# Seven half products instead of eight: the up and down products of a quantized FFN in pairs of token tiles

**Profile.** The page is one execution under the profiler, slowest core; times in us unless marked ns, Lnnn a source line. Parts: engine busy times, 40 slices in busy tenths (PEclk is TensorE's granted clock), DMA queues, the critical chain, the costliest instruction groups (busy, mean ns, idle before and its releaser), DMA issues.

```text
span 1126.2 us, 13772 instructions; the slowest of 8 cores (1110.2 to 1126.2 us)
## 1 busy us (share of the span) xinstructions
PE 1066.5 (95%) x5414; PEld 501.2 (45%) x5414; DVE 622.6 (55%) x1133; ACT 500.0 (44%) x603; POOL 205.2 (18%) x132
## 2 busy tenths in 40 slices
PE   4899889999999989979799999999999999999998
PEld 2344445554445444434344444444444444444443
DVE  4526556566576567746554744844744744744411
ACT  3435777878888837656422222222222222222110
POOL 0000002023433500554321021021021021011010
PEclk9999999999999999989999999999999999999999
DMA  8996998799979956799952352352352352341140
GB/s 271 299 315 227 331 331 284 253 325 296 320 255 321 307 172 197 179 209 213 204 129 57 66 122 56 67 122 46 76 122 50 72 122 47 67 94 44 51 112 38
DMA packets 202320, 193.39 MB, mean 172 GB/s; under 512 B 169872, under 2 KB 173968, under 8 KB 194832
## 3 DMA queue, kind: packets, MB, share of 16 engines
q1 hardware_dynamic: 179584, 162.10, 53.0%
q10 hardware_dynamic: 22672, 30.41, 9.3%
HBM read 142.16 MB, written 29.36 MB: 152 GB/s over the span
## 4 chain that ended last, share of the span: by engine, by line
PE 70%; DMA 10%; ACT 8%; DVE 7%; issue 3%; POOL 1%; ACTq 0%; SPq 0%; DVEq 0%; POOLq 0%
PE ps L613 34%; PE ps L604 20%; PE ps L433 12%; DMA wst<-wdT 5%; DMA wst<-wuT 4%; ACT ek L1284 2%; POOL wst L1443 1%; PE ps L460 1%; DMA wst<-wgT 1%; ACT wg L1243 1%; DVE nm L870 1%; DVE lg L863 1%; ACT wst L1228 1%; ACT wd L1243 1%; DVE bnst L823 1%
## 5 line engine op out<-in xcount | busy, mean ns | idle before, releaser
L613 PE MATMUL ps<-wg,aqT 128*128 128x512 fp8e4 x1024 | 246.7, 385 | 16.7 <-ACT silu L1395 14.6
L613 PE MATMUL ps<-wu,aqT 128*128 128x512 fp8e4 x1024 | 242.4, 380 | 0.1
L1395 ACT ACTIVATE silu<-ps,l 128x512 f32<-128x512 f32 x128 | 87.7, 685 | 306.4 <-PE ps L613 292.5
L1131 DVE SCALAR_TENSOR_TENSOR hmid<-ps,l,silu 128x512 f32<-128x512 f32 x128 | 95.8, 748 | 142.7 <-PE ps L613 101.0
L613 PEld LDWEIGHTS ps<-wg,aqT 128*128 128x128 bf16 x1024 | 99.1, 99 | 131.4 <-ACT silu L1395 16.6
L613 PEld LDWEIGHTS ps<-wu,aqT 128*128 128x128 bf16 x1024 | 100.4, 98 | 122.4 <-issue 2.2
L1455 POOL TENSOR_SCALAR hmid<-hmid,hsc 128x1024 f32<-128x1024 f32 x64 | 71.9, 1142 | 303.9 <-DVE hsc L1150 303.9
L433 PE MATMUL ps<-wck,xT 128*128 128x512 bf16 x512 | 117.1, 383 | 5.5 <-ACT vst L1304 5.5
L1443 POOL TENSOR_SCALAR wst<-wst,msum 128x2048 f32<-128x2048 f32 x42 | 83.2, 1983 | 185.8 <-DMA wst<-wuT 86.2
L1117 DVE SCALAR_TENSOR_TENSOR xr<-ps,hsc,xr 128x512 f32<-128x512 f32 x32 | 24.0, 751 | 166.8 <-PE ps L604 166.8
L433 PE MATMUL ps<-wv,xT 128*128 128x512 bf16 x448 | 106.2, 393 | 1.3 <-DVE wcq L883 1.3
(11 more groups left out here) (111 smaller groups left out, 1089.1 us busy)
## 6 DMA issues: line engine op xcount, KB each, us to landing
wst<-wuT SPq DMA_DIRECT2D x26, 1024.0 KB, 14.5
wst<-wgT SPq DMA_DIRECT2D x26, 1024.0 KB, 10.0
wst<-wdT ACTq DMA_DIRECT2D x19, 1024.0 KB, 8.4
xr<-x_own SPq DMA_DIRECT2D x32, 512.0 KB, 8.8
s_hq<-hqs SPq DMA_DIRECT2D x32, 512.0 KB, 4.6
wst<-wdT SPq DMA_DIRECT2D x13, 1024.0 KB, 10.1
xr<-x_oth SPq DMA_DIRECT2D x16, 512.0 KB, 12.0
y<-xr SPq DMA_DIRECT2D x16, 512.0 KB, 3.3
```

Of the source, the lines that this page charges most:

```text
L613: pe.put(e.matmul(out, a[:, c * 128:c * 128 + 128], w8[:, c * DI + 512 * oc:c * DI + 512 * oc + 512], start=(c == 0), stop=(c == CH - 1)), ...
L1131: v.put(e.scalar_tensor_tensor(hmid[:, 512 * oc:512 * oc + 512], U[oc % 2], l2[:, s + 6:s + 7], silu[:, (oc % 2) * 512:(oc % 2) * 512 + 51 ...
L1395: a.put(e.activation(silu[:, (oc % 2) * 512:(oc % 2) * 512 + 512], G[oc % 2], ACTF.Silu, bias=0.0, scale=l2[:, s + 5:s + 6]), "silu")
```

**Old kernel.**

| | us |
|---|---|
| kernel before, median of 3 runs | 1134.46 (1132.58 to 1138.94) |
| the profiled execution, its own time | 1127.74 |
| its span, slowest core | 1126.2 |
| TensorE matmul busy | 1066.5 (95%) |
| VectorE busy | 622.6 (55%) |
| ScalarE busy | 500.0 (44%) |
| GpSimd busy | 205.2 (18%) |

**Reference program.**

```python
def _weight_quant(w):                       # ternary: -1, 0, 1 times one scale
    scale = 1.0 / jnp.clip(jnp.mean(jnp.abs(w)), 1e-05)
    return jnp.clip(jnp.round(w * scale), -1.0, 1.0) / scale
def _act_quant(x):                          # whole numbers of -127..127 times a scale per row
    scale = 127.0 / jnp.clip(jnp.max(jnp.abs(x), axis=-1, keepdims=True), 1e-05)
    return jnp.clip(jnp.round(x * scale), -128.0, 127.0) / scale
def _bitlinear(x, w):
    return jnp.einsum('bsi,oi->bso', _act_quant(x), _weight_quant(w))
# x: (4, 4096, 1024); the FFN's inner width is 4096
x = x + attn(_layernorm(x))                 # softmax features of q and k, linear attention, 16 heads
h = _layernorm(x)
out = x + _bitlinear(silu(_bitlinear(h, w_gate)) * _bitlinear(h, w_up), w_down)
```

**Patch.** The change leaves tiles 0 to 3 as they were, but for where some pieces stand. Tiles 4 to 15 go in six pairs. The quantized activations of a pair (2 x 128 tokens) and a weight block are each cut in 2 x 2 blocks, and the 2 x 2 product of blocks is made by Strassen's scheme in Winograd's form, with seven block products and sums instead of eight products. All operands are small whole numbers (activations now in fp16, weights and their sums in fp8), so the sums are exact. An up group is seven products of four matmuls, a down stage seven of 16; the gate products stay as they are. GpSimd makes 24 blocks of weight sums once, which are kept in DRAM (`s_t`) and streamed into a ring of four SBUF slots; one sum per block stands in place in the weights (`t1u`, `t1d`). VectorE and GpSimd make the sums of activations and add up the results; ScalarE copies some banks to SBUF. The multiplication by silu goes from VectorE to GpSimd (`h_mul`). The residual rows x2 are stored to DRAM (`s_x2`) after the layer norm and loaded again for the output. The down products of a pair stand one pair late, behind the up and gate products of the next pair; the down products of tiles 1 to 3 follow the first pair's groups.

```diff
+    def up_block(r, g, c):
+        return wu8[...].rearrange("p (j i) -> p j i", i=DI)[
+            :, 4 * r:4 * r + 4, 512 * (2 * g + c):512 * (2 * g + c) + 512]
+    def down_block(r, q, c):
+        return wd8[...].rearrange("p (j i) -> p j i", i=D)[
+            :, 16 * r + 4 * q:16 * r + 4 * q + 4, 512 * c:512 * c + 512]
+    def quad(buf, o=0):
+        return buf[:, o:o + 2048].rearrange("p (j i) -> p j i", i=512)
...
+        def group(p, g):
+            n, a = 4 * (p - FP) + g, 2 * p
+            a1, b1, more, m = a + 2, a + 3, p < LP, p - FP - 2
+            pe.wait_ge("silu", 31 + 4 * n)
+            pe.wait_ge("aqT", a + 1)
+            half(a, 2 * g, G[0], wg8, "G")
+            if n:
+                pe.wait_ge("uC12", n)
+            else:
+                pe.wait_ge("h", 31)
+            up(A(0, 0), B(0, g, 0), U[0], "uP1")
+            if n:
+                pe.wait_ge("uC21", n)
+            else:
+                pe.wait_ge("h", 32)
+            pe.wait_ge("aqS", 4 * (p - FP) + 2)
+            up(As(2), Ts("uP6", n + 1), U[1], "uP6")
+            if more and g == 0:
+                if m >= 0:
+                    pe.wait_ge("vC21", m + 1)
+                else:
+                    pe.wait_ge("y", 2 if p == FP else 8)
+                ctx(a1, 0, KB[1])
+            if more and g == 3:
+                pe.wait_ge("cm", 3 * a1 + 2)
+                ctx(b1, 1, KB[2])
+            pe.wait_ge("silu", 32 + 4 * n)
+            if m >= 0:
+                pe.wait_ge("vC22", m + 1)
+                pe.wait_ge("vS7", m + 1)
+            pe.wait_ge("aqT", a + 2)
+            half(a + 1, 2 * g + 1, G[1], wg8, "G")
+            pe.wait_ge("uS1", n + 1)
+            up(A(0, 1), B(1, g, 0), U[0], "uP2")
+            pe.wait_ge("uS16", n + 1)
+            pe.wait_ge("t1u", g + 1)
+            up(As(1), B(0, g, 1), U[1], "uP5")
+            if more and g == 0:
+                if m >= 0:
+                    pe.wait_ge("vC12", m + 1)
+                ctx(a1, 1, KB[2])
+            if more and g == 2:
+                pe.wait_ge("cm", 3 * a1 + 3)
+                ctx(b1, 0, KB[1])
+            if more and g == 3:
+                pe.wait_ge("cm", 3 * b1 + 1)
+                ctx(b1, 2, KB[1])
+                aq_transposes(a1)
+            pe.wait_ge("silu", 33 + 4 * n)
+            half(a, 2 * g + 1, G[0], wg8, "G")
+            if n:
+                pe.wait_ge("uC22", n)
+                pe.wait_ge("uS7", n)
+            else:
+                pe.wait_ge("cm", 3 * 5 + 3)
+            pe.wait_ge("aqS", 4 * (p - FP) + 4)
+            up(As(3), Ts("uP7", n + 1), KB[0], "uP7")
+            pe.wait_ge("uC11", n + 1)
+            up(As(4), B(1, g, 1), U[0], "uP3")
+            if more and g == 0:
+                pe.wait_ge("cm", 3 * a1 + 1)
+                ctx(a1, 2, KB[1])
+            pe.wait_ge("silu", 34 + 4 * n)
+            half(a + 1, 2 * g, G[1], wg8, "G")
+            pe.wait_ge("uQ", n + 1)
+            up(A(1, 1), Ts("uP4", n + 1), U[1], "uP4")
+        def down_pair(m):
+            p = m + FP
+            a = 2 * p
+            L, X = down_lhs(p)
+            def full(lhs, r, h, out, done):
+                for c in range(16):
+                    o = (16 * r + c) * D + 512 * h
+                    pe.put(e.matmul(out, lhs[:, c * 128:c * 128 + 128],
+                                    wd8[:, o:o + 512], start=c == 0,
+                                    stop=c == 15), done if c == 15 else None)
+            def sums(lhs, out, done):
+                for q in range(4):
+                    t = Ts(done, 4 * m + q + 1)
+                    for c in range(4):
+                        k = 4 * q + c
+                        pe.put(e.matmul(out, lhs[:, k * 128:k * 128 + 128], t(c),
+                                        start=k == 0, stop=k == 15),
+                               done if c == 3 else None)
+            if m:
+                pe.wait_ge("vC21", m)
+            if p + 1 < LP:
+                pe.wait_ge("cm", 3 * (a + 5) + 3)
+            pe.wait_ge(*back_done(a, 0))
+            full(L[0], 0, 0, KB[1], "vP1")
+            if p < LP:
+                pe.wait_ge("silu", 48 + 16 * (m + 1))
+            else:
+                pe.wait_ge("vC22", m)
+                pe.wait_ge("vS7", m)
+            pe.wait_ge("vS3", m + 1)
+            sums(L[2], G[1], "vP7")
+            pe.wait_ge(*back_done(a, 1))
+            pe.wait_ge("vS1", m + 1)
+            full(L[1], 1, 0, KB[1], "vP2")
+            if m:
+                pe.wait_ge("vC12", m)
+            pe.wait_ge("vS2", m + 1)
+            sums(L[0], KB[2], "vP6")
+            pe.wait_ge("t1d", 4)
+            pe.wait_ge("vX", m + 1)
+            pe.wait_ge("vC11", m + 1)
+            full(X, 0, 1, KB[1], "vP5")
+            if p + 1 < LP:
+                aq_transposes(a + 5)
+            pe.wait_ge("vS4", m + 1)
+            pe.wait_ge("vS16", m + 1)
+            full(L[1], 1, 1, KB[2], "vP3")
+            pe.wait_ge(*back_done(a + 1, 1))
+            pe.wait_ge("vQ", m + 1)
+            sums(L[3], KB[1], "vP4")
+        for p in range(FP, LP + 1):
+            for g in range(4):
+                group(p, g)
+            if p == FP:
+                down(1, 0)
+                down(1, 1)
+                down(2, 0)
+                aq_transposes(2 * p + 3)
+                down(2, 1)
+                down(3, 0)
+                down(3, 1)
+            else:
+                down_pair(p - FP - 1)
+        down_pair(LP - FP)
...
+        def spill(t):
+            sp.wait_ge("x2", 3 * t + 3)
+            load(spilled(t)[0], x2_rows(t), xf(t))
+        def load_xy(t):
+            sp.wait_ge("XH", TKV)
+            if t >= 2:
+                sp.wait_ge(*y_done(t - 2))
+            sp.wait_ge(*spilled(t))
+            load(xy_done(t)[0], xy(t), x2_rows(t))
...
+        def aq_sums(p):
+            a11, a12, a21, a22 = (aqT[:, 512 * k:512 * k + 512]
+                                  for k in range(4))
+            s1, s2, s3, s4 = (aqS[:, 512 * k:512 * k + 512] for k in range(4))
+            k = 4 * (p - FP)
+            v.wait_ge("aqT", 2 * p + 2)
+            v.wait_ge("dH1", 48)
+            add(s1, a21, a22, "aqS")
+            v.wait_ge("aqS", k + 1)
+            add(s2, s1, a11, "aqS", ALU.subtract)
+            add(s3, a11, a21, "aqS", ALU.subtract)
+            v.wait_ge("aqS", k + 2)
+            add(s4, a12, s2, "aqS", ALU.subtract)
...
+        def sums_X(m):
+            p = m + FP
+            L, X = down_lhs(p)
+            if m:
+                v.wait_ge("vP5", m)
+            v.wait_ge("down", 8)
+            for r in range(2):
+                for h in range(2):
+                    v.wait_ge(*back_done(2 * p + r, h))
+            if p == LP:
+                v.wait_ge("G", 32 + 16 * (LP - FP + 1))
+            add(X[...], L[2], L[3], "vX")
+            v.wait_ge("vX", m + 1)
+            add(L[2], L[0], L[2], "vS3", ALU.subtract)
...
+        def group(p, g, background):
+            n, a, b = 4 * (p - FP) + g, 2 * p, 2 * p + 1
+            c0, c1, c2 = D * g, D * g + 512, D * g + 1024
+            if g:
+                row_max(p, g - 1, 1)
+            v.wait_ge("uR", n)
+            if p > FP + 1:
+                v.wait_ge("vR", p - FP - 1)
+            v.wait_ge("uP6", n + 1)
+            v.wait_ge("uS1", n + 1)
+            add(S16[...], U[1], S1[...], "uS16")
+            background[0]()
+            if p == FP:
+                v.wait_ge(*out_done(3, g))
+                v.wait_ge("unit", NU)
+            else:
+                v.wait_ge(*out_done(a - 2, g))
+                v.wait_ge(*out_done(b - 2, g))
+            v.wait_ge("uP2", n + 1)
+            add(hm(a, c0, c1), U[0], S1[...], "uC11")
+            v.wait_ge("uS16", n + 1)
+            v.wait_ge("uP5", n + 1)
+            add(SQ[...], U[1], S16[...], "uQ")
+            background[1]()
+            v.wait_ge("uQ", n + 1)
+            v.wait_ge("uS7", n + 1)
+            v.wait_ge("uP7", n + 1)
+            add(hm(b, c1, c2), KB[0], SQ[...], "uC22")
+            v.wait_ge("uP3", n + 1)
+            add(hm(a, c1, c2), U[0], SQ[...], "uC12")
+            background[2]()
+            v.wait_ge("uR", n + 1)
+            v.wait_ge("uP4", n + 1)
+            add(hm(b, c0, c1), U[1], SC[...], "uC21")
+            row_max(p, g, 0)
...
+            v.wait_ge("vP1", m + 1)
+            v.wait_ge("vX", m + 1)
+            add(L[0], X[...], L[0], "vS2", ALU.subtract)
+            if p < LP:
+                next_b(p + 1)
+            for t in (a, b):
+                k = y_scale(t)
+            v.after("dve", k)
+            v.wait_ge("vS1", m + 1)
+            v.wait_ge("vP2", m + 1)
+            v.wait_ge("vy", 4 * m)
+            add(SC[...], b11, S1[...], "vC11")
+            v.wait_ge("vC11", m + 1)
+            y(a, 0, SC[...])
+            v.wait_ge("vS2", m + 1)
+            add(L[1], L[1], L[0], "vS4", ALU.subtract)
+            v.wait_ge("vP6", 4 * m + 4)
```

(174 more changed lines are left out.)

582 lines of the change are left out of this document (457 added, 125 removed).

**Forecast.** The prediction took TensorE to bound the kernel where the change acts. From 1134.5 us it took 42 for removed matmuls and added 9 for the pairs, 5 for the end and 7 for the first tiles: about 1113, range 1098 to 1135.

**Outcome.** Change in run time: +6.9%.

The changed kernel takes 1213.95 us (median of 4 runs, 1205.5 to 1221.43) where the kernel before took 1135.72 in the same comparison. The ratio is 1.0687, 95% interval 1.0608 to 1.0765: about 78 us slower. Forecast was 1113. The chip has a second, slower state with a lower granted clock, and all times and ratios here are of executions in the faster one.

A forecast was written before the change was run, and what follows sets the result against it.

The forecast's parts named there:

- 192 matmuls, 42 us, all on the path: Six pairs: seven products for eight remove 192 up and down matmuls at 0.219 us each, 42 us off TensorE's path.
- 1 to 2 us a pair of waiting: In the pairs: VectorE's work fits but some banks come free late; 1 to 2 us a pair, 9 us in all.
- VectorE's new work: In each pair: fewer multiplications, more additions and activation sums take VectorE from 47 to 63 to 66 us of some 78.
- The way named as the strongest to the other side: VectorE and GpSimd chains hold TensorE back 2 us in each of 24 groups: 48 us, about 1152 us; chance of slower 0.15.
- The first tiles lose about 7 us: First tiles: DMA queues are already full, and spilled rows and weight sums join them, costing about 7 us.
- The end loses about 5 us: Last pair: rounding, storing and four overlapping turned loads precede its activation sums, covered by one 24 us down stage; about 5 us waiting.

**Why the prediction was wrong.**

**The main cause.** The change gives GpSimd far more work, VectorE stands still for much of it, and TensorE waits for VectorE: together this costs more than the removed matmuls are worth. The kernel took 1.0687 times the time of before. With 23 of GpSimd's 24 weight sums left out it took 1.0296 times, 44 us less; with GpSimd's work in the pairs cut to 16 columns 1.0467, 25 us less; with both 1.0175, 58 of the 78 us lost. Each of these is uncertain by some 10 us. TensorE's waits behind VectorE go with the work: in tiles 1 to 4 the median core had none before, 22 us in the changed kernel and 1 without the sums; in the three steady pairs it is 14 us in the mean, and none with GpSimd's work there cut. Some 28 us of the loss is matmul time on the lower level of TensorE's clock, which follows its waits. The removed matmuls, put back, cost about 13 us.

**"192 matmuls, 42 us, all on the path": the step that failed first.** The count and the rate were right (0.216 us each), but the rows that showed TensorE always busy were of a kernel with VectorE at 55%. In the changed one a pair of tiles lasts 86 to 87 us whether TensorE has 352 matmuls in it or, with the removed ones put back, 384; its work alone is 77.8 us (84.7 before, less 32 matmuls). The pair of before lasted 84.7. So in the steady pairs nothing was gained: the bound had moved off TensorE, to what VectorE hands it. The 13 us that the removed matmuls cost when put back show mainly at the end, where TensorE does bound (169.5 us from tile 14 on, instead of 159.4).

**"1 to 2 us a pair of waiting": measured about 9.** A pair took 86.7 us for 77.8 of work: about 5 us of waiting behind VectorE, 1.5 behind the loads that stream the weight sums back from DRAM, for which the sum had no term, and 3 of matmul time on the lower clock, for which it had none either. VectorE's new work was put at 63 to 66 us in a pair, and it was 70. The sum itself was fair: with GpSimd's work short it was 60. What was missing is that VectorE's instructions with two inputs in SBUF stand still while GpSimd works. A step of the layer norm on one column took 8.58 us, the length of GpSimd's eight roundings, where 0.22 us is its own time; half sums over 2048 columns took 1982 ns instead of 1224. The Trainium skill states this, in GPSIMD Engine Reference, section Specifications: the SBUF interfaces are shared with VectorE, with contention for instructions in a two-port mode "or with two SBUF inputs". The trace agrees: single-column instructions with one input kept 0.15 us in the middle of GpSimd's roundings, and additions of a PSUM bank to an SBUF operand kept 0.69 us beside a working GpSimd (one at 1145.54 us). The way named as the strongest to the other side, both engines slowed by working at once, was this one; it was given too small a chance.

**"The first tiles lose about 7 us": measured 33.** The prediction looked at the DMA queues, which were full, and took the spilled rows and sums as added traffic. Traffic was the smaller part: without the spilled rows 6 us came off, within the uncertainty. GpSimd's sums were the larger, in two ways. On every core VectorE stood still while GpSimd made them: a layer norm step on one column took 6.22 us, the product with silu stood behind it in VectorE's queue, and TensorE waited for that, 22 us on the median core in tiles 1 to 4. With the sums made but not stored this stayed, 28 us; with the sums left out it was 1. On the slowest core GpSimd's own order came on top. Three sums of 3.8 us stand between a tile's weight units; with two staging buffers the third waits for the first's store to land, there 16 us, twice; the weight units, ScalarE's conversion of them, silu and TensorE stand in a row behind it, and TensorE comes back at half clock (8 matmuls in 3.60 us, then in 2.88, then in 1.89). Without stores and their waits the kernel took 19 us less, without the making of the sums another 25, about 10 of it in tiles 6 to 8 (101.9 us instead of 111.8). Without the sums tiles 1 to 4 still took 110.4 us against 99.3.

**Tiles 4 to 8: no term of their own, measured 34.** Beyond the 1 to 2 us a pair the prediction had nothing for the stage of the first two pairs' groups, which took 196.0 us for 162.5 of work. Without the sums it took 183.1, and with GpSimd's work in the pairs cut as well 176.1.

**"The end loses about 5 us": right in kind, low in size.** Rounding, storing and four turned loads did come to light, with 13.55 us of TensorE waiting. The loads took 15.7 us to issue one behind the other, and the first was issued only after the last store had been; the prediction had let them overlap. From tile 14 to the end the kernel is 26 us over its work; this wait and some 7 us of matmul time on the lower clock are most of it.

**What stays open.** After both of GpSimd's burdens are taken away 20 us remain. By stages of the median core that kernel stands against before at +19 us in tiles 1 to 4, +7 in tiles 4 to 8, -14 in the three pairs (240.0 us) and +5 from tile 14 on, the wait of 14.0 us before the last down stage among them. Which of the loads, or the changed order, holds the first tiles then was not tried, and the +19 is itself rough: the kernel with the sums alone left out has the same work there and stands at +11. The loads of weight sums from DRAM, 6 us of TensorE's waits in the three pairs then, were never left out by themselves. Nor was the standing still of VectorE separated from GpSimd's own links in the chain: no run gives GpSimd's work its time without VectorE's being held up by it.

**What to carry to other kernels.**

Work taken from the busiest engine is worth what the next one has free, so before counting it as gain write down the new busy time of each engine per period and the chain from one bank's release to the next; a pair in which TensorE never rested was bound elsewhere once 8% of its matmuls were gone and VectorE had half as much again to do. One-time work on a side engine is not free when that engine's queue also feeds the main path: place it behind what others wait for, and give its stores enough buffers that it never waits for a landing. When two engines share a way to SBUF, count the tiny instructions too, for each may wait as long as the other's longest run.

**What the runs showed of the hardware.**

- A VectorE instruction with two SBUF inputs waited out a run of eight GpSimd instructions, 8.58 us for a 0.22 us instruction, without getting a turn between them; one-input instructions of the same size were not held up (0.15 us in the middle of four GpSimd roundings). A one-input instruction from SBUF to SBUF over 1024 fp32 columns was: 2.36 us beside GpSimd's work on a weight unit (core 6, at 470.57 us), 0.74 by itself.
- It holds the other way too: a GpSimd rounding that came while VectorE's two-input sum over 2048 columns ran took 2.08 us instead of 1.11 (core 2, at 1151.09 us).
- Stores of 256 KB issued by GpSimd took 17.8 us (median) and up to 26.3 us to land while the DMA engines were full (mean share 1.15).
- After standing still for 6.5 to 14 us TensorE's next 8 or 16 matmuls ran wholly or partly on the lower clock level: 3.60 us for 8 after 10.9 us, 5.14 us for 16 after 6.5 and 5.18 after 13.6, before it was back at 1.89 and 3.62 us. Over the changed kernel this made some 28 us.
